# Graph network kernel: VectorE ranks the edges in whole blocks, and layer 0 is staged anew

## The diff under test

- VectorE ranks a whole block of 14 steps at once: it compares each edge with 48 before it and 48 after it in the sorted order. The keys come from new host-side layouts (`dst_blocks`, `src_blocks`, `w_blocks`: every partition holds 14 edges in a row, with their neighbours around them). TensorE's transposes and its small products of the ranking go.
- `same_pool` is compared in quarters, and TensorE counts the 48 rows with a bf16 unit matrix in place of a tree of maxima on VectorE. VectorE makes the unit matrix from a scan and a small DMA across partitions.
- Two tiles of A are zeroed ahead of x instead of five. W0 is loaded by itself and early; the products `x @ W0` are not interleaved with the ranking.
- `GROUPS0` ends with groups of one row tile.
- On GpSimd the usual path stands right behind the branch. The normalization of layer 0's last chunk comes later in layer 1's order.

```diff
-GROUPS0 = [range(0, 5), range(5, 10), range(10, 15), range(15, 20), range(20, 23), range(23, NT)]
-GROUP = 8
-EQS = 8
+GROUPS0 = [range(0, 5), range(5, 10), range(10, 14), range(14, 18), range(18, 21), range(21, 23), range(23, 24), range(24, NT)]
+
+AROUND = BACK + CB + BACK
+QUARTERS = 4
...
-        AHEAD = GT
-        N_WEIGHT_LOADS = len(weights) + len(rows) + len(cols)
+
+        AHEAD = 2
+        N_WEIGHT_LOADS = len(weights) - 1 + len(rows) + len(cols)
...
+            sp.wait_ge(counted, 1)
+            sp.dma_start(own_no[:, :], count[0:1, :], allow_slow_non_contiguous=True
+                         ).then_inc(own_no_in, 16)
+            sp.dma_start(dst_b[:, :, :], dst_blocks.rearrange("p (b e) -> p b e", b=BLOCKS)).then_inc(edges_in, 16)
+            sp.dma_start(src_b[:, :, :], src_blocks.rearrange("p (b e) -> p b e", b=BLOCKS)).then_inc(edges_in, 16)
+            sp.dma_start(w_b[:, :, :], w_blocks.rearrange("p (b e) -> p b e", b=BLOCKS)).then_inc(edges_in, 16)
...
-            with pool.If(serial):
-                scatter_serially()
...
+            with pool.If(fast):
                 for b in range(BLOCKS):
                     zeroed(b)
...
+            v.tensor_tensor_scan(count[:, :], ones[:, :], ones[:, :], 0.0, ALU.mult, ALU.add).then_inc(counted, 1)
...
-            half = CH // 2
-            for h in range(2):
-                at = h * half
-                own = pool_key[:, BACK + at:BACK + at + half]
-                earlier = bass.AP(tensor=own.tensor, offset=own.offset - BACK, ap=[list(own.ap[0]), [1, BACK], [1, half]])
-                link(v.tensor_tensor(same_pool[:, :, :], own.unsqueeze(1).to_broadcast([P, BACK, half]), earlier, ALU.is_equal))
-                n = BACK // 2
-                while n >= 3:
-                    link(v.tensor_tensor(same_pool[:, 0:n, :], same_pool[:, 0:n, :], same_pool[:, n:2 * n, :], ALU.max))
-                    n //= 2
...
+            v.wait_ge(counted, 1)
+            v.wait_ge(own_no_in, 16)
+            v.tensor_scalar(ident_b[:, :], count[:, :], own_no[:, 0:1], None, ALU.is_equal).then_inc(ident_ready, 1)
+            piece = CH // QUARTERS
+            for q in range(QUARTERS):
+                own = pool_key[:, BACK + q * piece:BACK + (q + 1) * piece]
+                earlier = bass.AP(tensor=own.tensor, offset=own.offset - BACK, ap=[list(own.ap[0]), [1, BACK], [1, piece]])
+                if q >= 2:
+                    v.wait_ge(quarter_summed, q - 1)
+                v.tensor_tensor(same_pool[:, q % 2, :, :], own.unsqueeze(1).to_broadcast([P, BACK, piece]), earlier, ALU.is_equal
+                                ).then_inc(quarter_ready, 1)
...
-            def compare(i):
-                v.wait_ge(rows_ready, i + 1)
...
-                for u in range(WIDE):
-                    t = WIDE * i + u
-                    v.tensor_scalar(same_key[:, t % EQS, :], key_rows[i % 2][:, u * P:(u + 3) * P], key[:, t:t + 1], None,
-                                    ALU.is_equal).then_inc(eq_ready, 1)
...
+            def rank(b):
+
+                at = slice(CB * b, CB * (b + 1))
+                own = bank[KEYS][:, at].unsqueeze(1).to_broadcast([P, BACK, CB])
+                by_edge = same.rearrange("p d j -> p j d")
+                link(v.tensor_tensor(same, own, window(key_b, b, BACK + 1), ALU.is_equal))
+                link(v.tensor_tensor(same, same, window(w_b, b, 1), ALU.mult))
+                link(v.tensor_reduce(others[:, :], by_edge, AX.X, ALU.add))
+                v.tensor_tensor(total[:, at], others[:, :], w_b[:, b, 0:CB], ALU.add)
+                link(v.tensor_tensor(same, own, window(key_b, b, 0), ALU.is_equal))
+                link(v.tensor_reduce(later_one[:, :], by_edge, AX.X, ALU.max))
+                link(v.tensor_tensor(moved[:, :], later_one[:, :], aside[:, at], ALU.mult))
+                v.tensor_tensor(place_i[:, at], moved[:, :], key[:, at], ALU.add).then_inc(placed, 1)
+
+            rank(0)
+            rank(1)
...
+            for q in range(QUARTERS):
+                pe.wait_ge(quarter_ready, q + 1)
+                for d in range(BACK):
+                    last = pe.matmul(bank[POOL_COUNTS][:, q * piece:(q + 1) * piece], ident_b[:, :], same_pool[:, q % 2, d, :],
+                                     start=d == 0, stop=d == BACK - 1)
+                last.then_inc(quarter_summed, 1)
...
+            for t in range(NT):
+                turn_x0(t)
+                multiply_x0(t)
...
             for g in range(len(GROUPS0)):
                 for c in range(NG):
+                    if NG * g + c == 1:
+
+                        pe.wait_ge(placed, BLOCKS)
                     aggregate0(g, c)
```

More of the change, by code:

```diff
@@ L28 @@
 SLOTS0 = 2 * GT
-WIDE = 2
-VIEW = WIDE + 2
-BLOCKS, RUN = 28, 7
+BLOCKS, CB = 28, 14
 S_TURNS = 4
-BATCHES = BLOCKS * RUN
-CH = WIDE * BATCHES
-CB = CH // BLOCKS
+CH = BLOCKS * CB
 EP = CH * P
@@ L130, in build @@
         assert 2 * D + GT * GC <= 2 * RING * D
+        src_b = nc.alloc_sbuf_tensor_at("src_b", [P, BLOCKS, AROUND], I32, offset=place["rings"] + 4 * 2 * D)
+        dst_b = nc.alloc_sbuf_tensor_at("dst_b", [P, BLOCKS, AROUND], I32, offset=place["a_ring"])
+        assert BLOCKS * AROUND <= GT * GC
         x_turned = rings[:, 0:2, :].rearrange("p u (h n) -> p u h n", h=FH)
@@ L148, in in_picks @@
             return nc.alloc_sbuf_tensor_at(name, shape, dt, offset=at)
[L150 to L155, removed]
+        eq, seg_a, key = (in_picks(n, [P, CH]) for n in ("eq", "seg_a", "key"))
         place_i, total = in_picks("place_i", [P, CH], I32), in_picks("total", [P, CH])
@@ L170, in build @@
         h_rest = sb("h_rest", [P, 2, D])
+        w_b = nc.alloc_sbuf_tensor_at("w_b", [P, BLOCKS, CB + BACK], F32, offset=place["h_parts"])
+        assert 4 * BLOCKS * (CB + BACK) <= 6 * H_SLOTS * D + 8 * D
         listing = [place["h_parts"]]
@@ L233, in build @@
         rest, rests = in_half("rest", [P, CH]), in_half("rests", [P, CH])
-        same_pool = nc.alloc_sbuf_tensor_at("same_pool", [P, BACK, CH // 2], BF16, offset=place["xT"])
+        same_pool = nc.alloc_sbuf_tensor_at("same_pool", [P, 2, BACK, CH // QUARTERS], BF16, offset=place["xT"])
         assert 2 * BACK * (CH // 2) + 4 * (CELLS // P) <= 4 * FH * NP
         empty = nc.alloc_sbuf_tensor_at("empty", [P, CELLS // P], F32, offset=place["xT"] + 2 * BACK * (CH // 2))
+        count, own_no = in_early("count", [P, P]), in_early("own_no", [P, 1])
         pad_keys = in_early("pad_keys", [P, T])
         guards, upto = in_early("guards", [1, 2]), in_early("upto", [P, P])
[L240 to L247, removed]
+        key_b = in_early("key_b", [P, BLOCKS, AROUND])
+        others, later_one, moved = (in_early(n, [P, CB]) for n in ("others", "later_one", "moved"))
         aside_i = in_early("aside_i", [P, CH], I32)
@@ L292, in build @@
         bank = [psum[:, 512 * i:512 * (i + 1)] for i in range(8)]
-        key_rows, sums, RANKS = bank[0:2], bank[2:4], 4
+        POOL_COUNTS, RANKS, KEYS = 1, 0, 5
+        same = psum[:, 3 * 512:3 * 512 + BACK * CB].rearrange("p (d j) -> p d j", j=CB)
         def row_group(name):
@@ L308, in build @@
         dve = sem("dve")
-        rows_ready, eq_ready, summed, placed = (sem(n) for n in ("rows_ready", "eq_ready", "summed", "placed"))
+        counted, own_no_in = sem("counted"), sem("own_no_in")
+        ident_ready, quarter_ready, quarter_summed, placed = (
+            sem(n) for n in ("ident_ready", "quarter_ready", "quarter_summed", "placed"))
         rests_ready, ranked = sem("rests_ready"), sem("ranked")
@@ L396, in build @@
         BIASED = 3
[L397 to L400, removed]
         def tile0(g, c, k):
@@ L477, in _ @@
                     sp.dma_start(XA[0:N - full * P, full, :], x[full * P:N, :]).then_inc(x_in, 16)
-                    for c in range(AHEAD // GT):
-                        sp.wait_ge(a_zeroed[c], 16 * (GT + (c == 0)))
+                    sp.dma_start(W0s[:, :, :], weights[0][1]).then_inc(w0_in, 16)
+                    sp.wait_ge(fills_ready, 1)
+                    sp.dma_start(IL[0:CELLS, :].rearrange("(p c) o -> p (c o)", p=P), empty[:, :]).then_inc(il_zeroed, 16)
+                    sp.dma_start(IL[LIST0:LIST0 + CAP, :].rearrange("(p c) o -> p (c o)", p=P), pad_keys[:, :]).then_inc(il_zeroed, 16)
+                    for g, cell in enumerate((CELLS, LIST0 + CAP)):
+                        sp.dma_start(IL[cell:cell + 1, :], guards[0:1, g:g + 1]).then_inc(il_zeroed, 16)
+                    sp.wait_ge(a_zeroed[0], 16 * (AHEAD + 1))
                     sp.sem_inc(tiles_zero, AHEAD)
                 if t > AHEAD:
-                    sp.wait_ge(a_zeroed[(t - 1) // GT], 16 * ((t - 1) % GT + 1))
+                    sp.wait_ge(a_zeroed[(t - 1) // GT], 16 * ((t - 1) % GT + 1 + (t <= GT)))
                     sp.sem_inc(tiles_zero, 1)
                 sp.dma_start(A_rows[t * P:(t + 1) * P, :], AT[:, 0, :]).then_inc(a_zeroed[t // GT], 16)
[L486 to L490, removed]
```

(154 more changed lines are left out.)

57 lines of the change are left out of this document (8 added, 49 removed).

## The computation

```python
edge_index = jnp.stack([src, dst])
x = _layernorm(x + _L0_gnn_ref(x, edge_index, edge_weight, W, b), axis=-1)
x = _layernorm(x + _L1_gnn_ref(x, src, dst, edge_weight, ...), axis=-1)
x = _layernorm(x + _L2_gnn_ref(x, src, dst, edge_weight, ...), axis=-1)
x = _layernorm(x + _L3_gnn_ref(x, src, dst, ...), axis=-1)

def _L0_gnn_ref(x, edge_index, edge_weight, weight, bias):
    support = x @ weight
    row, col = (edge_index[0], edge_index[1])
    messages = edge_weight[:, None] * support[col]
    output = jax.ops.segment_sum(messages, row, num_segments=N)
    return output + bias
```

## The kernel as it stood

| what | value |
|---|---|
| median of 3 runs | 2397.94 us (2397.29 to 2398.77) |
| profiled execution, time | 2396.71 us |
| profiled execution, span | 2395.2 us |
| TensorE matmul busy | 2057.2 us (86%) |
| VectorE busy | 1489.0 us (62%) |
| GpSimd busy | 1312.3 us (55%) |
| ScalarE busy | 579.6 us (24%) |

### Profiler output for the unedited kernel

One profiled execution on the slowest core, in us unless ns is written; L12 is line 12 of the kernel. 1 busy time (PEld: TensorE's weight loads), 2 busy tenths in 40 slices (PEclk: granted clock), 3 DMA queues, 4 the chain that ended last, 5 costly groups with the idle time before them and its releaser, 6 DMA issues. The chain is left out here.

```text
span 2395.2 us, 34818 instructions
## 1 busy us (share of the span) xinstructions
PE 2057.2 (86%) x12056; PEld 1533.8 (64%) x12056; DVE 1489.0 (62%) x2836; ACT 579.6 (24%) x1195; POOL 1312.3 (55%) x1302
## 2 busy tenths in 40 slices
PE   1888899899799998999858688789998889999994
PEld 1777788788699997888846355337554465544353
DVE  8998811103745447434353569994679975579875
ACT  0001100000455443555453322232110022110015
POOL 1777777776777777777000336743557433356421
PEclk9968999999899999999978899999999999999997
DMA  8671035334455553655421567874667634556512
GB/s 333 274 241 55 2 111 165 123 99 144 127 159 147 141 138 94 156 149 146 123 57 44 171 242 263 316 276 139 213 222 249 221 103 137 184 193 230 181 34 69
DMA packets 163627, 387.40 MB, mean 162 GB/s; under 512 B 45792, under 2 KB 70634, under 8 KB 160270
## 3 DMA queue, kind: packets, MB, share of 16 engines
q1 hardware_dynamic: 114622, 320.27, 40.1%
q0 software_dynamic: 48848, 65.06, 9.9%
HBM read 256.00 MB, written 129.21 MB: 161 GB/s over the span
## 5 line engine op out<-in xcount | busy, mean ns | idle before, releaser
L1925 PE MATMUL bank<-o_ring,h_parts 128*128 128x392 bf16 x3600 | 666.3, 333 | 71.3 <-DVE XA L1260 42.6
L718 POOL DMA_INDIRECT rings<-pool_in,list_src x408 | 407.4, 999 | 454.5 <-DVE rings L1272 248.5
L1925 PEld LDWEIGHTS bank<-o_ring,h_parts 128*128 128x128 bf16 x3600 | 330.9, 98 | 382.5 <-DVE XA L1260 91.4
L1260 DVE TENSOR_TENSOR XA<-bank,XA 128x784 f32<-128x784 f32 x456 | 439.1, 968 | 122.0 <-PE bank L1925 121.0
L693 POOL DMA_INDIRECT places_and_list<-il_val,il_idx x392 | 435.3, 1110 | 139.1 <-issue 132.7
L634 POOL DMA_INDIRECT adjacency<-total,place_i x392 | 375.7, 958 | 146.9 <-issue 115.9
L1038 DVE TENSOR_TENSOR lo_ring<-a_ring,hi_ring 128x640 fp32r<-128x640 f32 x250 | 204.4, 827 | 263.7 <-ACT x_hi_ring L1472 258.9
L1783 PE MATMUL bank<-hi_ring,x_hi_ring 128*128 128x320 f32 x1000 | 232.9, 315 | 22.8 <-DVE lo_ring L1038 16.4
L1466 ACT ACTIVATE hi_ring<-a_ring 128x640 fp32r<-128x640 f32 x250 | 184.4, 738 | 222.0 <-DMA a_ring<-adjacency 197.4
L1785 PE MATMUL bank<-lo_ring,x_hi_ring 128*128 128x320 f32 x1000 | 230.4, 312 | 0.0
L1787 PE MATMUL bank<-hi_ring,x_lo 128*128 128x320 f32 x1000 | 230.1, 312 | 0.0
(11 more groups left out here) (288 smaller groups left out, 2480.9 us busy)
## 6 DMA issues: line engine op xcount, KB each, us to landing
a_ring<-adjacency SPq DMA_DIRECT2D x315, 320.0 KB
running_max<-rings SPq DMA_DIRECT2D x102, 512.0 KB, 3.5
adjacency<-AT SPq DMA_DIRECT2D x25, 1600.0 KB, 7.4
o_ring<-picks SPq DMA_DIRECT2D x50, 784.0 KB, 5.8
o_ring<-places SPq DMA_DIRECT2D x25, 784.0 KB, 7.3
picks<-o_ring SPq DMA_DIRECT2D x25, 784.0 KB, 5.2
a_ring_b<-adjacency SPq DMA_DIRECT2D x60, 320.0 KB, 5.0
rings<-pool_in,list_src POOLq DMA_INDIRECT x408, 4.1
```

What stands on the lines that cost most here:

```text
L718: pool.indirect_dma_start(out=g_ring[:, u, :], out_offset=None, in_=H[l], in_offset=bass.IndirectOffsetOnAxis(ap=list_src[:, t:t + 1], axis=0)
L1260: v.tensor_tensor(run, got, run, ALU.max).then_inc(chunk_free, 1)
L1925: last = pe.matmul(out[o], h_parts[:, m % H_SLOTS, part, f * P:(f + 1) * P], o_ring[:, m % O_SLOTS, cols[o]], start=l < 2 and part == 0 an ...
```

## Expected

GpSimd's scatters were taken as the bound: 40 + 392 x 1.27 = 538 us, plus 6 us landing, then the last tiles until 574 us against 603, 29 us less. Predicted was 2368 us, range 2353 to 2384 us.

## On the chip

The edit saved 1.0% of the run time.

The changed kernel takes 2380.07 us as the median of 8 runs (2366.12 to 2384.07), the kernel before in the same rounds 2401.1 us (2394.95 to 2406.52). The ratio is 0.990, with a 95% interval of 0.9876 to 0.9925: 1.0% faster, where 1.2% was forecast. The profiled execution took 2372.46 us, with a span of 2370.9 us against 2395.2 before. Runs of one and the same kernel lie up to 18 us apart here, so single traces are compared by their inner times and kernels by their medians.

What follows compares the result with a forecast made beforehand.

Steps and rivals of the forecast that it cites:

- the tree of maxima: On VectorE ahead of the first scatter: removed, 5.33 us for each of two halves, about 11 us.
- the splitting of the weights: Ahead of the first scatter: removed, about 6 us, estimated.
- the list's work: Work on the list that stood before the first placed group, ahead of the first scatter: removed, about 8 us by estimate.
- wider keys: Ahead of the first scatter: wider key arithmetic added, about 3 us.
- a first block: Ahead of the first scatter: ranking the first block added, five passes over 672 elements, about 5 us.
- GpSimd bounds the kernel: Where the change acts, 392 scatters on GpSimd set the time, about 1.27 us a step with all gaps.
- no gain in itself: Ranking ends by about 190 us instead of 305; this only lets TensorE drain its backlog and wait for scatters.
- The end of layer 0: TensorE ends tiles 23 and 24 at 574 us, against 603 before: 29 us less.
- the landing: After the scatters end at 538 us, their landing adds 6 us.
- without a gap: On TensorE, tiles 23 and 24 directly follow tiles 21 and 22, from near 552 until 574 us.
- The rival of the clock: TensorE's clock halves, last four tiles take 86 us, not 43; layer 0 ends at 616, kernel 2411 us; slower: chance 0.06.
- Nothing gives the gain back: After layer 0, GpSimd's later list keeps slack, having waited 62.4 us for VectorE, so the gain stays.

## Afterwards

### Why the prediction was right, and where its steps were off

**The main cause.** The kernel became faster because the first scatter on GpSimd starts at 38.3 instead of 60.2 us, with 392 steps of 1.27 us behind it that did not change. With 22 us of needless VectorE work put ahead of the first scatter, and all else as changed, the kernel took 2400.2 us, against 2379.4 with the change and 2404.8 before on the same chip: 20.8 of 25.3 us were gone. The prediction said this, with the first scatter at 40 us.

**What made the start early.** It was forecast that the tree of maxima (11 us), the splitting of the weights (6 us) and the list's work (8 us) would leave the way to the first scatter, and wider keys (3 us) and a first block (5 us) come in. The traces bear the size out. The tree is gone: the comparisons of neighbours take 10.4 us in four parts, where they took 10.2 in two, TensorE counts their rows beside them and holds VectorE up for 1.7 us only; the keys take 3.36 us, a block 4.9 us (33.0 to 37.9 us). That is 21.9 us less to the first scatter, where 20 was forecast. The forecast's own terms give less, though: 60 less 25 and plus 8 is 43 us, not 40. What they leave out is that the first group of the old ranking goes as well (2.4 and 6.7 us of VectorE's time before the first scatter), while the work between, with the wider keys, grew by 4.7 us and not by 3. The splitting of the weights took 5.0 us and the list's work 7.3 us.

**The step that was half said: "GpSimd bounds the kernel".** It did: the time from the first scatter set the end of layer 0. But a second bound stood close behind it. In the kernel before, TensorE ranked until 304 us and then had 281 us of products for layer 0 (1300 records of 0.216 us). It waited for loads only twice, 10 us in all:

```profile
474.45 4.14 PE L1808 MATMUL bank<-xT,a_ring_b 128*128 128x256 f32 x8 [6.34 <-DMA a_ring_b<-adjacency]
...
545.14 10.29 PE L1808 MATMUL bank<-xT,a_ring 128*128 128x256 f32 x34 [3.75 <-DMA a_ring<-adjacency]
```

However early the scatters, TensorE would have been done with layer 0 near 592 instead of 602 us (an estimate, 602 less these 10). With the early scatters kept and TensorE alone held until 299 us, it waited for no load, was done at 586 us, and the kernel took 2389.2 us, 9.8 us more than with the change. With the scatters late and the products early it took 2400.2 us, with both late (TensorE from 302 us) 2402.8 us. So beside late scatters the early products bring 2.5 us, which the runs do not resolve; beside late products the early scatters bring 13.6 us; both together bring 23.3 us. The prediction called the early end of the ranking "no gain in itself", and no run speaks against that; it added that TensorE can then drain its backlog, and gave this no price. The price is the 9.8 us, and by estimate some 5 more had TensorE been held until 304 us as in the kernel before.

**The end of layer 0: the right number from two wrong terms, by luck.** Forecast was 574 us, and 574.4 us came out. The scatters had landed nearly 8 us earlier than forecast (536.4 against 544 us): the start came 1.7 us earlier, the 392 steps took 496 us and not 498, and the landing took 2.0 us where 6 had been carried over from before. Tiles 21 and 22 could so start at 522 us instead of 530. But tiles 23 and 24 did not run "without a gap", and the last tiles took longer than counted: 23.6 us for tiles 21 and 22 and 28.7 us for the last two, where 22 each had been counted. A group of one tile gives VectorE a chunk every 2.2 us, while its row of sum, statistics and scaling takes 5.7 us, so TensorE waited for it, 0.89 and 3.89 us at a time, and its last 10 records took 4.11 us instead of 2.43. With the old groups of three and two tiles the last sum of layer 0 came 3 to 5 us later. The new groups brought at most that.

**The rival of the clock.** It was forecast as the way to a slower kernel that TensorE's granted clock would fall in the waits and the last four tiles run at half of it (43 us more). It does fall. Windows of TensorE, kernel after, around the start of tiles 21 and 22 (stretch, busy us, records, granted clock, DMA share, GB/s):

```profile
500.00:522.00 22.00, 6.04 (x29) 0.70 0.15 32
522.00:527.00 5.00, 4.95 (x14) 0.61 1.03 395
527.00:532.00 5.00, 5.00 (x25) 1.00 0.35 127
532.00:537.00 5.00, 5.00 (x25) 1.00 0.13 13
```

After a wait of 16 us the products start at the lower level, 1.2 GHz (a mean grant of 0.61 from 522 to 527 us), and from 527 us on they have the upper one, 2.4 GHz (1.00). The 42 records take 11.22 us where the kernel before has 42 in 9.23 us: 2 us for the restart, not 43. The last chunk ran at the lower level again (a mean grant of 0.59 from 570.2 to 574.4 us), 1.7 us longer than the one before, but VectorE was behind by then and did not wait for it. The mean granted clock of the run fell from 0.948 to 0.916 beside a gain of 1.0%: much of that fall lies in stretches in which TensorE mostly waits (0.70 from 500 to 522 us, busy for 6.0 of 22 us), and there it costs nothing. The Trainium skill, "TensorE: Matmul & The Clock Gate", section "What's actually happening", says that an idle array is clocked at half rate and that activity releases it; these rows agree.

**"Nothing gives the gain back": wrong.** From layer 0's last product to the end, the trace before has 1793 us (2395.2 - 602) and the profiled one after 1796.5 us (2370.9 - 574.4). For the forecast only the slack of GpSimd was examined (62.4 us, then 58.9), and that part held. Left out was the normalization of layer 0's last chunk, which the change moved behind the first work of layer 1. It first adds to the gain: from VectorE's last sum of layer 0 to the first product of layer 1 it is 13.1 and 12.9 us in two traces without the change and 9.7 to 9.8 us in six with it. Then it takes 2.1 to 2.4 us back, as a wait of TensorE for `lo_ring` 22 us into layer 1, in all six and in neither of the others. Layers 1 and 2 as a whole took 575.6 and 576.2 us without and 577.8 to 586.4 us with the change; what goes beyond that wait varies from trace to trace, and its cause is open. In the first pair of traces the change was 27.7 us ahead at layer 0's last product, 29.4 us at the first product of layer 1 (589.8 against 619.2 us) and 24.3 us at the end.

**Why 2380 and not 2368.** Of the 12 us, 3 are the kernel before itself, whose median was 2401.1 in the rounds of the comparison and 2397.9 ahead of them. At layer 0's last product the gain was 27.7 us where the forecast took off 30 (29 by its own sum), and 3.4 us were lost behind it. The last 3 us lie between the two profiled executions (24.3 us apart) and the medians (21.0 us apart), well within the spread of the runs.

### What to carry to other kernels

Where one engine feeds another step by step, ask when the first step can leave: 22 us of work ahead of it moved the end by 21 us, although GpSimd itself became no faster. But look for the second path before you price it: in a stage that is scattered, loaded and multiplied in a pipeline another engine can stand close behind the bound, and then each repair alone gives only a part (here 13.6 and 2.5 of 23.3 us). Smaller last groups help only until the next engine's time per chunk is the longer one.

### What the runs showed of the hardware

- The landing of the last scatters, as GpSimd waited for it, varied from 2.0 to 6.4 us (2.02, 3.49, 4.30, 6.28 and 6.40 us in different kernels). The two longest are those of the kernel before; which transfers stood beside them was not separated.
- 392 indirect transfers of 128 single elements ran at 1.27 us each whether VectorE was busy with the ranking (passes with an operand in PSUM) or nearly idle beside them: 48 in 60 us in both stretches (GpSimd busy for 45.67 us from 60 to 120 us and 45.66 us from 180 to 240 us, VectorE for 57.44 and 5.96 us). Other work of VectorE was not tried beside them.
- The same kernel gave 2366 to 2389 us over its runs, and two traces of it put most of that behind layer 0: first product of layer 1 at 589.8 and 592.0 us, ends at 2370.9 and 2387.4 us.
